# The image loops of four engines written out, in a kernel of convolution-style attention, linear attention and routing

## What was changed

`over_images` and the loop of GpSimd use a Python `for` in place of `Fori`: the instructions of images 0 to 6 are emitted seven times, with constants where the register of the counter entered a wait's value or a DMA's address. The branches back and the register arithmetic for `it` go. TensorE calls the same helper, which gives it the program that it had. The two `Fori`s of `routing`'s engines and all data instructions stay as they are.

```diff
@@ over_images(engine, front, back)
             front(0)
-            with engine.Fori(0, B - 1) as it:
+            for it in range(B - 1):
                 back(it, True)
             back(B - 1, False)
@@ gpsimd
-            with pool.Fori(0, B - 1) as it:
+            for it in range(B - 1):
                 row_of_maxima(it)
                 for_residual(it)
@@ tensor
-            front(0)
-            for it in range(B - 1):
-                back(it, True)
-            back(B - 1, False)
+            over_images(pe, front, back)
```

## The computation

```python
def reference(x, ...):
    # block 1: group norm, qkv, softmax attention of 8 heads over 1024 tokens, projection, residual
    xn = _group_norm(xf, gn_w, gn_b)
    qkv = jnp.einsum('oc,bct->bot', qkv_w, xn) + qkv_b[None, :, None]
    weight = jax.nn.softmax(jnp.einsum('bct,bcs->bts', q * scale, k * scale), axis=-1)
    h = jnp.einsum('bts,bcs->bct', weight, v)
    x = xf + jnp.einsum('oc,bct->bot', proj_w, h) + proj_b[None, :, None]
    # block 2: layer norm, exponential features of q and k, linear attention, residual
    t = t + _L1_attn_ref(_ln_t(t), Wqkv, Wout, bout, proj)
    # block 3: layer norm, gates, 8 Sinkhorn steps, top tokens of each expert, expert matmul, scatter-add
    t = t + _L1_ffn_ref(_ln_t(t), gate_w, experts)
```

## Baseline

| | before |
|---|---|
| median of 3 executions | 1747.01 us (1741.45 to 1747.99) |
| profiled execution, its time | 1749.45 us |
| profiled execution, its span | 1747.8 us |
| PE busy over the span | 1449.0 us (83%) |
| DVE busy | 1190.4 us (68%) |
| ACT busy | 930.7 us (53%) |
| PE busy, 570 to 760 us | 178.70 of 190 us, granted clock 0.98 |
| PE busy, 1330 to 1520 us | 168.56 of 190 us, granted clock 0.88 |
| instruction queue q8 | 77 packets, 1.26 MB, 0.3% of the DMA engines' time |
| instruction queue q14 | 83 packets, 0.67 MB, 0.1% |

### Profiler output for the unedited kernel

The page is one execution under the profiler, slowest core; times in us unless marked ns, Lnnn a source line. Parts: engine busy times, 40 slices in busy tenths (PEclk is TensorE's granted clock), DMA queues, the critical chain, the costliest instruction groups (busy, mean ns, idle before and its releaser), DMA issues. The chain is left out here.

```text
span 1747.8 us, 25669 instructions
## 1 busy us (share of the span) xinstructions
PE 1449.0 (83%) x8884; PEld 844.3 (48%) x8884; DVE 1190.4 (68%) x1961; ACT 930.7 (53%) x1234; POOL 59.7 (3%) x61
## 2 busy tenths in 40 slices
PE   4898989899989998999989998999899989511144
PEld 3336653566347633764366436653566355311024
DVE  4797649855985598658976687669765973477612
ACT  3774658465855585558646774578365844100002
POOL 1000000000000000000000000000000000000330
PEclk9999979999999999999999999999998998655557
DMA  5403450047004700371035203440245003300329
GB/s 145 109 1 75 101 141 1 25 109 184 1 25 93 176 25 25 73 164 57 8 90 132 89 1 91 106 122 1 60 100 157 1 1 73 113 0 0 127 50 365
DMA packets 62256, 140.54 MB, mean 80 GB/s; under 512 B 12817, under 2 KB 33041, under 8 KB 62097
## 3 DMA queue, kind: packets, MB, share of 16 engines
q1 hardware_dynamic: 52624, 106.88, 24.7%
q0 software_dynamic: 9472, 31.72, 5.6%
HBM read 35.80 MB, written 27.00 MB: 36 GB/s over the span
## 5 line engine op out<-in xcount | busy, mean ns | idle before, releaser
L784 ACT ACTIVATE probs<-ps 128x1024 f32<-128x1024 f32 x512 | 490.7, 1035 | 117.3 <-PE ps L473 112.6
L1122 DVE TENSOR_TENSOR dacc<-dacc,probs 128x1024 f32<-128x1024 f32 x320 | 368.9, 1220 | 1.6 <-ACT probs L784 1.6
L473 PE MATMUL ps<-q_st,k_st 97*128 97x512 f32 x1024 | 326.4, 444 | 9.8 <-DMA q_st<-probs 6.6
L473 PEld LDWEIGHTS ps<-q_st,k_st 97*128 97x128 f32 x1024 | 183.2, 199 | 237.0 <-ACT probs L784 175.7
L505 PE MATMUL ps<-probs,v_sb 128*32 128x512 f32 x2048 | 274.1, 607 | 0.0
L1091 DVE RECIPROCAL rec<-ps 128x512 f32<-128x512 f32 x32 | 107.4, 3358 | 56.4 <-PE ps L487 56.4
L1437 ACT ACTIVATE t_out<-rps 128x512 f32<-128x512 f32 x16 | 8.9, 595 | 221.4 <-PE rps L1425 196.5
L1119 DVE TENSOR_TENSOR dacc<-probs 128x1024 f32<-128x1024 f32 x64 | 73.8, 1195 | 43.4 <-ACT probs L784 43.4
L835 ACT ACTIVATE probs<-ps 128x1024 f32<-128x1024 f32 x64 | 65.6, 1025 | 59.1 <-PE ps L602 59.1
L505 PEld LDWEIGHTS ps<-probs,v_sb 128*32 128x32 f32 x2048 | 44.3, 109 | 102.6 <-issue 79.1
L373 PE MATMUL ps<-xn_hi,w_hi 128*128 128x512 f32 x256 | 82.8, 405 | 9.0 <-DVE xn_lo L1034 8.3
(11 more groups left out here) (208 smaller groups left out, 2143.2 us busy)
## 6 DMA issues: line engine op xcount, KB each, us to landing
q_st<-hi SPq DMA_DIRECT2D x256, 128.0 KB, 2.4
k_st<-hi SPq DMA_DIRECT2D x128, 128.0 KB, 2.4
q_st<-lo SPq DMA_DIRECT2D x128, 128.0 KB, 2.4
probs<-in_x POOLq DMA_DIRECT2D x8, 1024.0 KB, 5.4
k_st<-lo SPq DMA_DIRECT2D x64, 128.0 KB, 2.4
t_sb<-in_x POOLq DMA_DIRECT2D x8, 1024.0 KB, 5.3
t_rows<-t_tok SPq DMA_DIRECT2D x8, 1024.0 KB, 5.4
ln_rows<-t_sb SPq DMA_DIRECT2D x8, 1024.0 KB, 7.1
```

What stands on the lines that cost most here:

```text
L473: mm = pe.matmul(ps[:, 2 * (n % BANKS) + i, :], k_st[0:STACK + 1, h, kt * P:kt * P + P], q_st[0:STACK + 1, h, half * HALF:half * HALF + HA ...
L784: act.activation(probs[:, n % RING, :], two_banks(2 * (n % BANKS)), ACT.Exp, scale=QK_SCALE).then_inc(exp_done, 1)
L1122: ins = dve.tensor_tensor(acc, acc, probs[:, n % RING, :], ALU.add)
```

## Expected

TensorE was taken to set the pace in the image stage, busy 178.70 of 190 us. Seven loop edges at about 0.3 us each gave 1747 - 2 = 1745 us, with 1734 to 1753 us to hold 8 times in 10.

## Timing with the edit

Slower: a run takes 0.52% more time than it did.

Written out, the kernel takes 1756.07 us (median of 22 executions, 1744.22 to 1766.30) against 1746.99 us for the loops (22 executions, 1738.87 to 1754.83): a ratio of 1.0052, with a 95% interval of 1.0034 to 1.0070. It is slower, by some 9 us. The profiled execution of after took 1764.49 us with a span of 1762.7 us. Only two of the 22 took longer, so that its trace shows the effect large; five took under 1749 us, like the loops.

The account below looks back on a forecast made before the run.

Parts of the forecast that it names:

- Waits against a register cost nothing on the path inside an image: Image stage, attention units: a unit from copy to copy takes 18.73 us both looped and written out, so no gain there.
- VectorE's lateness at the loop's edge goes, but isn't passed on: Loop's edge: the branch back makes VectorE's first sum 1.74 us late; removed in seven images, but VectorE catches up anyway.
- The sum: Whole kernel: 7 loop edges save 0 to 0.5 us each, say 0.3, about 2 us in all.
- The clock "was lower in some images and can fall elsewhere": TensorE's granted clock, lower in some images, can fall elsewhere; set against the sum as an uncertainty, without a size.
- the scatter of the executions: Executions of the kernel before differ by 6.5 us, set against the summed gain as an uncertainty.
- The rival: Every image: fresh code delays start and first unit, 2.9 us each, 20 us in all; slower by over 0.5%: chance 0.11.

## Review

### Why the prediction was wrong

It said 1745 us, within 0.5% of before; measured were 1756.07 us, above its range and slower beyond the interval of the ratio (1.0034 to 1.0070).

- *Waits against a register cost nothing on the path inside an image.* True for the units of the attention stage (the 16 slots from one copy of ScalarE to the next), 18.73 us in both kernels. Elsewhere one small VectorE step, in a chain that TensorE waits for, followed its predecessor after 0.38 us in the loop and after 0.20 us written out, a hitch of 0.18 us. The prediction compared the units alone and didn't see it.
- *VectorE's lateness at the loop's edge goes, but isn't passed on.* It went (first sum 2.89 us after the first exponential, 4.63 us before), and it brought no visible gain: from the edge to the projection an image took 91.79 us before and 91.77 us after.
- *The sum: 0 to 0.5 us less for each of seven images, 2 us in all.* At the same kind of clock drop the stretch from an image's edge to the next image's middle took 96.79 us instead of 97.00 us, which is 1.5 us over seven images. That the size holds is luck: the sum took it from the edge, where nothing was gained, and the 0.2 us came from the step inside the body.
- *The clock "was lower in some images and can fall elsewhere".* This is the step that failed. The prediction named TensorE's clock beside the scatter of the executions and gave it no term in the sum. But the change itself moved it, and the written-out kernel runs at a lower clock. Before, four images in a row ran at 0.98 in 180.8 to 181.0 us each; after, none did, and they took mostly 183.4 to 183.9 us at 0.95 to 0.96 or 185.4 us at 0.95, with VectorE and ScalarE as busy as ever. The median clock went from 0.906 (44 executions of the loop kernel) to 0.898 (22 of the written-out one), and at 1.175 us per 0.001, the slope among the 44, that is 9.4 us; measured were 9.1 us.
- *The rival, fresh code that makes every image begin late and its first unit longer, at 1767 us.* It didn't come about. In a written-out image whose edge had as short a drop of the clock as the loop's, ScalarE idled 6.07 us ahead of the first exponential and reached the first copy 814.42 - 793.48 = 20.94 us later, against 6.31 us and 20.87 us in the loop. The slow start of the last image of the kernel before, from which the rival's price was taken, thus goes with its clock, as the prediction had held.

```profile
793.48 4.69 ACT L781 ACTIVATE probs<-ps 128x1024 f32<-128x1024 f32 x5 [6.07 <-PE ps L473]
...
814.42 0.60 ACT L774 ACTIVATE h_sb<-ps 128x512 f32<-128x512 f32 x1 [2.18 <-PE ps L505]
```

The main cause of the loss is therefore TensorE's lower clock, and not the written-out code as such. What shows it best is a kernel with all loops kept and one VectorE step of 0.2 us less in each image: it took 1759.06 us, 0.91% more than with the step, at a median clock of 0.894, and no image in its trace kept the 0.98 clock. With VectorE alone written out the kernel took 0.94% more, at 0.895. With three such steps added to the loops it took 15 us more, where 4.8 us were added. So a change of tenths of a microsecond in each image, a saving too, is enough to lower the clock.

The way back is not shown. With a step of 0.2 us put back into the written-out kernel the loss shrank to 0.35% at a clock of 0.902. With 0.16 us put back one trace had images of 180.7 us at 0.98 again, but nine of 12 executions stayed above 1751 us, at the same median clock of 0.898 as without; the time lay 0.24% above the loops, with an interval from -0.04% to 0.52%. And with everything but VectorE written out, which keeps the hitch, 0.38% were lost all the same.

Three things stay open. Why a length of about 180.8 us would keep the drops in a cheap place from one image to the next is argued from the equal images and was not tried by itself. Each trace is one execution: those of the loop kernel ranged from 0.896 to 0.916 in clock, so that not all of them need have four such images in a row. And the hitch of 0.18 us in the loop's code is seen, not explained.

### What to carry to other kernels

Where TensorE runs close to its limit with short idle times that recur with each turn of a loop, list length and granted clock turn by turn. Equal turns at a high clock may be luck, and then any edit, a gain too, can cost several microseconds: here 0.2 us less in each of eight images cost 0.91%. Judge a change of a few tenths of a microsecond by the time at equal clock over many executions, and don't read differences below the scatter about that line (1.5 us for a single execution here). Shortening the idle times themselves, so that the drops go for good, was not tried.

### What the runs showed of the hardware

- A drop of the clock did not follow from the idle time or from the work just before it: after 2.32 us of idle time eight matmuls took 3.70 us at full clock, after 2.31 us the same eight took 5.40 us with the clock at half, though in both traces TensorE had run the same matmuls, to 0.02 us, at full clock over the 73.6 us before.
- The price was large: an image with the same work took 180.8 us at a mean clock of 0.98 and 185.4 us at 0.95, 2.5% more.
- Looped code had costs on VectorE. One step inside the body came 0.18 us later than written out, in all seven looped images and at the same place of the chain, in each of the four traces whose kernel loops VectorE, and in no image of the four in which it is written out. And the first sum began 3.9 to 4.9 us after the first exponential in five of the seven looped images of the trace of before, 2.89 us in the other two; with VectorE written out it was always 2.89 us.
- ScalarE written out waited a little longer at one place of each image, 1.79 us and not 1.73 us: written-out code was not faster everywhere.
